# A graph layer on one core: node tiles spread over 18 ticks instead of 13, chunk sums a tick later, selections three ticks ahead

**Profiler page.** One profiled execution on the slowest core, in us unless ns is written; L12 is line 12 of the kernel. 1 busy time (PEld: TensorE's weight loads), 2 busy tenths in 40 slices (PEclk: granted clock), 3 DMA queues, 4 the chain that ended last, 5 costly groups with the idle time before them and its releaser, 6 DMA issues.

```text
span 1598.3 us, 37667 instructions
## 1 busy us (share of the span) xinstructions
PE 1415.6 (89%) x10236; PEld 1041.7 (65%) x10236; DVE 1169.7 (73%) x4881; ACT 1118.8 (70%) x2709; POOL 1128.4 (71%) x1167
## 2 busy tenths in 40 slices
PE   3634989999999999999999999999999999999996
PEld 3533766666666666666666666666666666666665
DVE  5788677677777777777777777767777777777765
ACT  4937667777777777777777777777777777776663
POOL 7778777777667667676776677676776676677771
PEclk9965999999999999999999999999999999999997
DMA  8821122222222222222222222222222222222221
GB/s 216 227 75 44 50 60 65 61 56 61 55 59 61 55 60 60 59 57 59 59 57 59 58 58 59 59 58 58 59 57 59 59 57 59 59 58 63 62 59 33
DMA packets 96982, 105.95 MB, mean 66 GB/s; under 512 B 24263, under 2 KB 78267, under 8 KB 96779
## 3 DMA queue, kind: packets, MB, share of 16 engines
q0 software_dynamic: 37024, 75.90, 18.9%
q1 hardware_dynamic: 59754, 27.67, 6.2%
HBM read 90.66 MB, written 12.82 MB: 65 GB/s over the span
## 4 chain that ended last, share of the span: by engine, by line
PE 55%; DVE 28%; ACT 7%; issue 6%; DVEq 2%; ACTq 1%; DMA 0%; SPq 0%
PE ps L713 23%; PE ps L702 11%; PE ps L691 8%; DVE ones_hot L1230 6%; ACT blocks L874 4%; DVE gh L1237 2%; PE ps L683 2%; PE ps L660 1%; DVE ones_hot L1229 1%; PE ps L665 1%; PE ps L656 1%; PE ps L610 1%; DVE st L1328 1%; DVE nodes L1325 1%; PE ps L646 1%
## 5 line engine op out<-in xcount | busy, mean ns | idle before, releaser
L539 POOL DMA_INDIRECT gh<-messages,idx x1093 | 1064.8, 974 | 417.0 <-issue 286.5
L874 ACT CAST blocks<-ps 128x396 f32 (+1 forms) x1512 | 774.3, 512 | 345.4 <-PE ps L702 203.4
L713 PE MATMUL ps<-mem,blocks 128*128 128x385 bf16 x3528 | 751.1, 327 | 0.0
L702 PE MATMUL ps<-ones_hot 128*128 128x396 bf16 (+1 forms) x1512 | 463.7, 332 | 94.8 <-ACT blocks L874 59.5
L1230 DVE TENSOR_SCALAR ones_hot<-iota_r,key 128x396 bf16<-128x396 f16 (+1 forms) x1512 | 475.0, 337 | 24.9 <-PE ps L702 22.7
L713 PEld LDWEIGHTS ps<-mem,blocks 128*128 128x128 bf16 x3528 | 343.0, 98 | 174.6 <-issue 0.5
L691 PEld LDWEIGHTS ps<-gh 128*128 128x128 f32 x2314 | 402.7, 194 | 54.6
L691 PE MATMUL ps<-gh 128*128 128x64 f32 x2314 | 407.8, 260 | 0.0
L702 PEld LDWEIGHTS ps<-ones_hot 128*128 128x128 bf16 x1512 | 167.1, 111 | 176.3 <-DVE ones_hot L1230 124.1
L1246 DVE TENSOR_TENSOR nodes<-nodes,ps 128x128 f32 x223 | 64.2, 288 | 175.7 <-PE ps L691 138.5
L1229 DVE TENSOR_SCALAR ones_hot<-iota_l,idx 128x128 bf16<-128x128 bf16 x504 | 127.1, 252 | 0.2 <-issue 0.2
(11 more groups left out here) (201 smaller groups left out, 1459.0 us busy)
## 6 DMA issues: line engine op xcount, KB each, us to landing
gh<-messages,idx POOLq DMA_INDIRECT x1093, 2.6
nodes<-in_x_dram SPq DMA_DIRECT2D x95, 64.0 KB, 2.1
out_dram<-nodes SPq DMA_DIRECT2D x95, 64.0 KB
mem<-in_x_dram SPq DMA_DIRECT2D x13, 448.0 KB
messages<-mem SPq DMA_DIRECT2D x12, 448.0 KB, 3.7
messages<-blocks SPq DMA_DIRECT2D x2, 448.0 KB, 3.2
mem<-in_x_dram,idx POOLq DMA_INDIRECT x54
gh<-in_src_dram SPq DMA_DIRECT2D x1, 768.0 KB
```

Of the source, the lines that this page charges most:

```text
L539: return nc.gpsimd.indirect_dma_start(out=gat[:, s % 4, k * D:(k + 1) * D], out_offset=None, in_=table, in_offset=bass.IndirectOffsetOnAxi ...
L702: nc.tensor.matmul(psA[b % 2][:, 0:n], low[:, j, :], R[:, b % NSEL, 0:n], start=True, stop=True).then_inc(built, 1)
L713: last = nc.tensor.matmul(psD, A[:, hi, 0:DCOL], parts[:, hi, 0:3 * D + 1], start=hi == 0, stop=hi == NT - 1)
L874: nc.scalar.copy(A[:, hi0:hi1, ds(at, DWIN)], psA[b % 2][:, 0:n].rearrange("p (i c) -> p i c", c=DWIN)).then_inc(taken, 1)
```

**Old kernel.**

| | before |
|---|---|
| median of 3 runs | 1601.39 us (1600.12 to 1602.39) |
| profiled execution, its own time | 1600.09 us |
| its span | 1598.3 us |
| TensorE matmuls busy | 1415.6 us (89%) |
| VectorE busy | 1169.7 us (73%) |
| ScalarE busy | 1118.8 us (70%) |
| GpSimd busy | 1128.4 us (71%) |
| mean granted TensorE clock | 0.971 |

**Reference program.**

```python
h = relu(layernorm(x))
msg = relu(h[src] @ W1a.T) @ W1b.T
agg = segment_sum(msg, dst) / max(count(dst), 1)
agg = layer_norm(agg, ln1_g, ln1_b)
fx = layer_norm(h + (h - agg) * w, ln2_g, ln2_b)
out = x + relu(concat([fx, agg], 1) @ W2a.T) @ W2b.T
```

**Modification.** Every operation of a node tile gets a new tick: the tile spans 18 ticks instead of 13, and operations that follow each other on different engines stand one to five ticks apart, most of them two or less. `add_chunk` moves from the first tick of the next chunk to its second. The dense sum, its placing and its adding move one tick later. Selections are made three ticks ahead instead of two, in seven buffers instead of six.

```diff
-NSEL = 6
+NSEL = 7
...
-            start[t] = begins(r + 1) + 5 + i * (9 if len(fresh) > 2 else 14)
+            start[t] = begins(r + 1) + 6 + i * (9 if len(fresh) > 2 else 14)
             if t > 1:
-                start[t] = max(start[t], start[t - 2] + 13)
+                start[t] = max(start[t], start[t - 2] + 18)
...
-        free[lane[t]] = start[t] + 13
-    TICKS_ALL = start[NT - 1] + 14
+        free[lane[t]] = start[t] + 18
+    TICKS_ALL = start[NT - 1] + 19
...
-        if 0 <= r < NP and o >= 2:
-            i, n = o - 2, TICKS - 2
+        if 0 <= r < NP and o >= 3:
+            i, n = o - 3, TICKS - 3
...
 # TensorE (the sums of a tile stay at o == 1)
-                        if o == 5:
+                        if o == 7:
                             turn_agg(t, q)
-                        if o == 7:
+                        if o == 12:
                             turn_fx(t, q)
-                        if o == 9:
+                        if o == 14:
                             hidden(t, q)
-                        if o == 11:
+                        if o == 16:
                             project(t, q)
...
-                        if p == combine_tick(r) + 2:
+                        if p == combine_tick(r) + 3:
                             place(r)
...
 # ScalarE
-                        if o == 2:
+                        if o == 3:
...
                             node_h(t, lane[t], turn[t])
...
-                        if o == 2:
+                        if o == 4:
                             std_sum(*at)
-                        if o == 4:
+                        if o == 6:
                             scale_sum(*at)
-                        if o == 6:
+                        if o == 8:
                             scale_agg(*at)
-                        if o == 4:
+                        if o == 9:
                             std_mix(*at)
-                        if o == 6:
+                        if o == 11:
                             scale_mix(*at)
-                        if o == 8:
+                        if o == 13:
                             scale_fx(*at)
-                        if o == 10:
+                        if o == 15:
                             relu_hidden(*at)
...
 # VectorE
-                for p in range(-1, TICKS_ALL):
+                for p in range(-2, TICKS_ALL):
...
-                        if k == 0 and s:
+                        if k == 1 and s:
                             add_chunk(s - 1)
...
-                            if p == combine_tick(r):
+                            if p == combine_tick(r) + 1:
                                 sum_dense(r)
-                            if p == combine_tick(r) + 3:
+                            if p == combine_tick(r) + 4:
                                 add_dense(r)
                                 shift(r)
...
-                            if o == 2:
+                            if o == 3:
                                 agg_stats(*at)
-                            if o == 3:
+                            if o == 5:
                                 agg_norm(*at)
-                            if o == 3:
+                            if o == 6:
                                 weigh_h(*at)
-                            if o == 4:
+                            if o == 8:
                                 mix_stats(*at)
-                            if o == 5:
+                            if o == 10:
                                 mix_norm(*at)
-                            if o == 12:
+                            if o == 17:
                                 residual(*at)
...
-                    for b in build_at.get(p + 2, ()):
+                    for b in build_at.get(p + 3, ()):
                         ready_block(b)
```

More of the change, by code:

```diff
@@ L144, in gnn_kernel @@
         for i, t in enumerate(fresh):
-            start[t] = begins(r + 1) + 5 + i * (9 if len(fresh) > 2 else 14)
+            start[t] = begins(r + 1) + 6 + i * (9 if len(fresh) > 2 else 14)
             if t > 1:
-                start[t] = max(start[t], start[t - 2] + 13)
+                start[t] = max(start[t], start[t - 2] + 18)
     T_LAST = begins(NP)
-    free = [start[t] + 13 for t in range(done[NP - 1] - 2, done[NP - 1])]
+    free = [start[t] + 18 for t in range(done[NP - 1] - 2, done[NP - 1])]
     free = dict(zip((done[NP - 1] % 2, 1 - done[NP - 1] % 2), free)) | {2: T_LAST, 3: T_LAST}
@@ L164, in gnn_kernel @@
         before[t] = max((i for i in range(t) if lane[i] == lane[t]), default=None)
-        assert before[t] is None or start[t] >= start[before[t]] + 13
+        assert before[t] is None or start[t] >= start[before[t]] + 18
         assert t == 0 or start[t] > start[t - 1]
     def nodes_at(p):
-        return [(t, p - start[t]) for t in range(NT) if 0 <= p - start[t] < 14]
+        return [(t, p - start[t]) for t in range(NT) if 0 <= p - start[t] < 19]
     def sums_after(t):
```

**Effect.** Change in run time: -2.4%.

| | before | after |
|---|---|---|
| median | 1601.84 us (1600.12 to 1602.39, 4 runs) | 1562.97 us (1560.96 to 1564.77, 4 runs) |
| profiled execution, its own time | 1600.09 us | 1562.49 us |
| its span | 1598.3 us | 1560.6 us |

The ratio is 0.9759, with a 95% interval of 0.9742 to 0.9776: faster by 38.9 us, or 2.4%.

What follows compares the result with a forecast made beforehand. TensorE was taken to bound the steady part, busy 281.13 of 300 us. From 1601.4 us, 48 us of its waits come off and 3 us of later drain are added: about 1556 us, range 1536 to 1587.

Steps and rivals of the forecast that it cites:

- The main cause: ScalarE's square root of the mix waits 32.1 us for VectorE, block copies queue behind; TensorE waits 48.2 us at L702.
- The step that failed: Chunk a tick older, selections a tick earlier relieve VectorE's 133.8 us chunk wait and TensorE's 25.2 us selection wait.
- The term of 48 us: At TensorE's selection matmul L702, about two thirds of 73 us of waits go, near 48 us.
- The end: After the loop, node tiles of 18 ticks may drain a little later, costing 3 us.
- GpSimd not the next bound: GpSimd waits 127.3 of the 1390 us, so it needs 1263 us, below TensorE's 1303 us.
- The strongest way to slower: ScalarE's waits only move within the tick, TensorE keeps its 73 us, node tiles cost 8 us: 1609 us; slower 0.09.

**Why the prediction was right in its total and wrong in one cause.**

The forecast was 1556 us (1536 to 1587); measured are 1562.97 us, 38.9 us faster where 45 us were expected. That the two lie so close is in part luck: the 18-tick node tiles gave more than was forecast for everything (63 us by themselves), and a collision that the prediction didn't see took 26.9 us back.

**The main cause, forecast rightly.** The prediction said that ScalarE takes the square root of a node tile's mix in the tick in which VectorE makes its input, that block copies queue behind it, and that TensorE waits for a PSUM bank. This is the main cause. With the root alone put back beside its producer the changed kernel took 1592.45 us, so 29.5 of the 38.9 us hang on that one tick. In the kernel before, with the root alone moved behind the copies of its tick, the time fell from 1601.07 to 1570.57 us. ScalarE was busy 70% of the time in the kernel before, and the wait at the root was 32.1 us; it counted because of what stood behind it in ScalarE's order. The root is about half of what the node tiles' new ticks are worth: with them alone the kernel took 1537.26 us, 33 us less than with the root alone moved. These 33 us lie with the other hops and with the 12.5 us for which ScalarE still stood at the moved root; no run separates them. The granted clock doesn't explain the gain: it was 0.956 to 0.965 in the runs of the changed kernel, 0.956 to 0.961 with the root put back, and 0.964 to 0.972 in those of the kernel before.

**The step that failed: VectorE's chunk and selections.** The prediction counted the chunk's age and the selections' lead as part of the gain. VectorE's 133.8 us wait for the chunk did shrink to 14.2 us, but the two edits (chunks added a tick later, selections made three ticks ahead), alone on the kernel before, made it slower, 1623.45 us against 1600.48 us, and the later add alone took 1643.97 us. There the wait only moved on: VectorE stood 122.2 us for the node tile's sums instead of 42.5 us, ScalarE stood 45.7 us at the root instead of 30.9 us, and TensorE's wait for the copies grew from 46.3 to 66.8 us. The node tiles' 18 ticks alone gave more than the whole gain. The length of VectorE's wait, on an engine that was busy 73% of the time, was no measure of what its removal is worth.

**What the prediction didn't see.** The whole change is 26 us slower than its node part. The tick in which the dense sum is now added is that of the scale for the edge tile whose messages TensorE makes; VectorE does 1.5 us of dense work first, and ScalarE stands 38.2 us instead of 10.3 us for the scale (L925). With the scale issued ahead of the dense work, and nothing else altered, the changed kernel took 1536.07 us: 26.9 us were lost in that collision. It is akin to the one that was mended, an operation of ScalarE that waits in front of a block copy; but here TensorE needs that operation itself, too. In the period around 777 us the edge tile's transpose (L671) started 0.34 us later than with the scale first, and the L702 behind it, which needs the copy, 0.69 us later.

**The term of 48 us.** It was to be two thirds of the 73.4 us that TensorE waits at L702 from 150 to 1540 us. In the kernel after these waits are 49.6 us (34.5 and 15.1), so 23.8 us went, a third. Waits at L671 and L660 are new or larger (6.5 and 6.4 us), and over the loop, which is 39 us shorter with about the same matmuls, TensorE's idle time fell by 19.5 us only, from 88.2 to 68.6 us. The other half is inside the busy time: it fell from 1301.8 us for 9484 matmuls to 1282.4 us for 9492. So the waits that the term was made of fell by half of what was forecast, and the loop was still only 9 us short of the 48 us. Two pieces of the changed kernel's chain of waits show how busy time can shrink with a wait (start us, length us, what):

```profile
1509.76 0.32 PE ps L702
1510.08 0.66 PE ps L713 x4
```

A lone L702 shows 0.32 us, four L713 of like size behind one another 0.66 us, 0.16 us each. So a matmul that comes after a wait is recorded with 0.32 us though it takes half of that in a stream, and a wait shorter than the difference shows no idle time at all. The Trainium skill, Perfetto Trace Analysis, section Identifying the Most-Contended Engine, states that matmul busy share isn't a good measure of how close a kernel is to roofline, since pipelined matmuls look smaller in the trace. The trace agrees: from 700 to 1000 us the matmuls rose by 3.3% and the busy time by 1.5%.

**The end.** 3 us were put on the later drain. From the last gathered tile's matmul to the end it is 22.9 us before and 24.6 us after, 1.7 us more.

**GpSimd not the next bound.** The prediction took GpSimd's 127.3 us of waits in 1390 us as room, and its need as 1263 us. It isn't the bound of this kernel's loop, but the need was too small: with 64.7 us of waits left in 1351 us it fills 1286 us, since the 0.30 us between two gathers show by themselves only where it doesn't wait (292.6 us of them now, 267.9 us before). Where the kernel is 27 us faster, with the scale ahead of the dense work, 18.6 us of room are left in 1350 us. At the end of the changed kernel GpSimd does set the pace. Its chain of waits from 1515 to 1532 us is nearly all gathers (start us, length us, what); the last four periods have no edge tile that spares a gather:

```profile
1523.39 0.95 POOL gh L539
1524.33 0.30 issue
1524.64 0.95 POOL gh L539
```

A gather takes 1.25 us there, 0.95 us of its own and 0.30 us between two, and where every tick has a gather the ticks can't be shorter than that on average. This pace was read from the trace, and no run altered it.

**The strongest way to slower** was that ScalarE's waits only move elsewhere. Part of it happened, at L925, and cost 26.9 us; it wasn't enough to turn the sign.

**What to carry to other kernels.**

Where engines run a common list in program order, look on each engine for a short operation that waits in front of work on which the bottleneck hangs, and move it one tick later or behind that work; here one 0.29 us root was worth about 30 us. Judge a wait by what stands behind it, not by its length: moving VectorE off its wait of 133.8 us for the chunk brought nothing that these runs show. When a block of work moves by a tick, list what else is in its new tick on that engine, and what the other engines take from it in the next.

**What the runs showed of the hardware.**

What ScalarE stands for in front of a copy can come out on TensorE in full: in the tile around 774 us of the kernel before, ScalarE was done with its last operation at 772.71 us and began the copy at 774.17 us, 1.46 us later (0.99 us of waiting, the root's 0.29 us and 0.18 us between), and TensorE stood idle for 1.41 us, as the two PSUM banks of the kernel hold no more than two products. In the changed kernel with the root put back, ScalarE waited 22.4 us at it and the kernel lost 29.5 us. The Trainium skill, Perfetto Trace Analysis, section Matmuls under Optimizing Tensor Performance, wants independent matmul groups to rotate through PSUM banks so that emptying one overlaps the next group; by that rule two banks give overlap, and these runs show that it holds only as long as the emptying engine isn't standing at something else.

The recorded idle time of TensorE understated what its waits cost: of the 39 us that went from the loop, 19.5 us were recorded as less idle time and 19.5 us as less busy time for about the same matmuls (9484 and 9492).
